# Two-layer graph network, 32 graphs of 256 nodes: message layers with both graphs of a pair in the partitions, two running maxima, and norms' sums on ScalarE

**Profiler page.** How to read it: one execution, slowest core, us unless ns; L and a number is a source line. 1 busy time by engine, 2 the same in 40 slices (tenths; PEclk the granted TensorE clock), 3 DMA queues, 4 the chain that set the end, 5 groups by cost and what they waited for, 6 DMA issues and landing times.

```text
span 703.0 us, 16676 instructions
## 1 busy us (share of the span) xinstructions
PE 634.8 (90%) x5883; PEld 438.1 (62%) x5885; DVE 594.9 (85%) x687; ACT 474.4 (67%) x944; POOL 371.3 (53%) x677
## 2 busy tenths in 40 slices
PE   6897999999999999999999999999999999998891
PEld 4565666666666666766666676666667666665551
DVE  5889898889899998989899898989988898998901
ACT  2565668677776877777686777767776776767511
POOL 3143526455464656546455664555566455545464
PEclk8899999999999999999999999999999999999997
DMA  3100000000100101010000100000010001000001
GB/s 93 39 20 21 2 20 21 20 20 21 28 19 2 27 21 28 20 28 21 7 21 21 28 21 28 20 27 3 20 28 21 27 21 28 2 9 1 10 0 22
DMA packets 22345, 14.61 MB, mean 21 GB/s; under 512 B 11768, under 2 KB 22138, under 8 KB 22266
## 3 DMA queue, kind: packets, MB, share of 16 engines
q1 hardware_dynamic: 20902, 13.26, 7.0%
q10 hardware_dynamic: 1364, 0.30, 0.2%
HBM read 11.46 MB, written 2.10 MB: 19 GB/s over the span
## 4 chain that ended last, share of the span: by engine, by line
PE 68%; DVE 21%; ACT 5%; issue 4%; ACTq 1%; POOL 1%; DVEq 0%; POOLq 0%
PE main_ps L509 26%; DVE ext L872 20%; PE pool_ps L488 6%; PE pool_ps L500 5%; PE pool_ps L598 4%; PE pool_ps L549 4%; PE pool_ps L584 3%; PE pool_ps L458 3%; PE pool_ps L551 3%; PE pool_ps L550 3%; PE pool_ps L564 2%; PE pool_ps L571 2%; PE pool_ps L478 1%; ACT onehot L718 1%; ACT u_p L734 1%
## 5 line engine op out<-in xcount | busy, mean ns | idle before, releaser
L872 DVE TENSOR_TENSOR ext<-main_ps,ext 128x1024 f32<-128x1024 f32 x384 | 469.8, 1224 | 63.9 <-PE main_ps L509 51.7
L509 PE MATMUL main_ps<-onehot,tab_t 32*128 32x256 f32 x3328 | 243.8, 403 | 16.0 <-DVE ext L872 11.9
L509 PEld LDWEIGHTS main_ps<-onehot,tab_t 32*128 32x128 f32 x3328 | 149.8, 184 | 79.7 <-DVE ext L872 42.8
L718 ACT ACTIVATE onehot<-pool_ps,mbias 128x512 f32<-128x512 f32 (+1 forms) x224 | 142.9, 653 | 39.3 <-PE pool_ps L500 39.1
L500 PE MATMUL pool_ps<-adjt_all,match 128*128 128x256 bf16 x448 | 83.7, 280 | 8.7 <-ACT onehot L718 4.1
L488 PE MATMUL pool_ps<-ident,table 128*128 128x128 f32 x416 | 72.7, 288 | 20.8 <-ACT n_parts L761 10.9
L669 ACT ACTIVATE tab_t<-pool_ps 128x512 f32<-128x512 f32 (+1 forms) x128 | 65.8, 520 | 35.3 <-PE pool_ps L488 35.2
L488 PEld LDWEIGHTS pool_ps<-ident,table 128*128 128x128 f32 x416 | 46.2, 141 | 54.4 <-ACT onehot L718 18.9
L884 DVE TENSOR_TENSOR table<-table,c_val 128x104 f32<-128x104 f32 (+3 forms) x128 | 74.6, 583 | 5.3 <-ACT c_val L669 4.5
L500 PEld LDWEIGHTS pool_ps<-adjt_all,match 128*128 128x128 bf16 x448 | 30.2, 98 | 50.5 <-issue 21.1
L1147 POOL TENSOR_TENSOR r_h<-n_parts,rz 128x256 f32<-128x256 f32 x16 | 11.8, 737 | 82.6 <-ACT n_parts L761 82.6
(11 more groups left out here) (134 smaller groups left out, 1010.4 us busy)
## 6 DMA issues: line engine op xcount, KB each, us to landing
adj_f<-in_adj_tr SPq DMA_DIRECT2D x32, 256.0 KB, 3.1
x_t<-in_x_tr SPq DMA_DIRECT2D x32, 64.0 KB, 2.1
out<-y_out SPq DMA_DIRECT2D x16, 128.0 KB, 3.0
match<-in_match SPq DMA_DIRECT2D x1, 448.0 KB, 4.4
w_ext<-in_w_post ACTq DMA_DIRECT2D x2, 48.0 KB
w_ms<-in_w_post ACTq DMA_DIRECT2D x2, 48.0 KB
ident<-in_ident SPq DMA_DIRECT2D x1, 64.0 KB
w_sum<-in_w_post ACTq DMA_DIRECT2D x1, 48.0 KB
```

The source lines that it names most:

```text
L509: return pe.matmul(main_ps[:, at:at + N], tab_t[b][rows, i * P:(i + 1) * P], onehot[i // 2][rows, t * N:(t + 1) * N], start=True, stop=True)
L718: act.activation(onehot[d][:, 0:n], pool_ps[:, c:c + n], ACT.Relu, bias=mbias[:]).then_inc(emptied, 1)
L872: dve.tensor_tensor(ext[b][:], main_ps[:, c:c + 2 * BANK], ext[b][:], ALU.max).then_inc(folded, 1)
```

**Timings so far.**

| what | before |
|---|---|
| time, median of 3 runs | 706.8 us (703.68 to 708.16) |
| time of the profiled execution; its span | 705.08 us; 703.0 us |
| PE, DVE, ACT, POOL busy in the span | 634.8, 594.9, 474.4, 371.3 us |
| PE, DVE, ACT, POOL busy from 340 to 640 us | 280.86, 267.58, 219.82, 167.80 us |
| granted TensorE clock from 340 to 640 us | 1.00 |
| PE busy in the last 23 us | 7.96 us |

**Task.**

```python
def pna(x, adj, W_pre, b_pre, W_post, b_post):            # layer 0
    h_mod = concat([x_i, x_j]) @ W_pre + b_pre            # for every pair (i, j) of nodes
    deg = adj.sum(-1); mean = (adj * h_mod).sum(j) / deg
    std = sqrt(relu((adj * h_mod**2).sum(j) / deg - mean**2) + 1e-5)
    mx, mn = max and min of h_mod over the neighbours j
    m = concat([mean, mx, mn, std]); log_deg = log(deg + 1)
    return concat([x, m, m * log_deg / 4.86, m * 4.86 / log_deg]) @ W_post + b_post
def ggnn(h, A, ...):                                      # layer 1
    m = relu(relu(h @ W1 + b1) @ W2 + b2)
    msg = relu(A @ m)
    r, z = sigmoid(...); n = tanh(i_n + r * h_n)          # gates from msg and h
    return (1 - z) * n + z * h
x = layernorm(x + pna(x, adj, ...)); x = layernorm(x + ggnn(x, adj, ...))
```

**Change tried.**

- FIRST copies two tiles of each graph (0 and 1) into two accumulators, the halves of a wider `ext`. FOLD takes 11 tiles and not 12, alternating between the halves, and EXT has a third maximum, of the two halves.
- The message layers hold one graph in partitions 0 to 63 and the other in 64 to 127: two transposes for four, products for the two graphs in different parts of the array, biases of the second layer by a product with ones.
- One square root for a pair, for two before.
- The sums of both norms come from ScalarE's `accum_out`, four instructions each; VectorE's reductions and its centring are gone, and GpSimd centres.
- Each result leaves in two stores, not one. Some weights are loaded later.
- All step tables have new numbers, with an order of its own for the first and the last pair.

```diff
+def in_order(steps):
+    def place(n, j):
+        middle, first_, last_ = steps[n]
+        return SPAN * j + (first_ if j == 0 else last_ if j == NPAIR - 1 else middle)
+    pairs = [(n, j) for j in range(NPAIR) for n in steps]
+    return [(n, Pair(j)) for n, j in sorted(pairs, key=lambda p: place(*p))]
...
+FOLDS = [tuple((i,) for i in range(2, NT))] * 2
+COPIES = [(0, 1)] * 2
+HALF = GT * N
...
+def copies_through(q, b, n):
+    return q(N_COPIES, sum(map(len, COPIES[:b])) + n + 1)
+def read_by(s):
+    j, r = divmod(s, 2 * SLOTS)
+    b, i = divmod(r, SLOTS)
+    if i in COPIES[b]:
+        return 0, copies_through(Pair(j), b, COPIES[b].index(i))
+    return Pair(j)(2 * N_FOLDS, b * N_FOLDS + fold_of(b, i) + 1), 0
...
-        ext = [sb(f"ext{i}", [P, GT * N]) for i in range(2)]
+        ext = [sb(f"ext{i}", [P, 2 * GT * N]) for i in range(2)]
...
             def h_transpose(q, c, past):
-                for t in range(TB):
-                    i = pe.transpose(pool_ps[0:D, c + t * P:c + (t + 1) * P], h[:, t, :], ident[:])
+                for nh in range(H):
+                    i = pe.transpose(pool_ps[:, c + nh * P:c + (nh + 1) * P],
+                                     h[:, 2 * nh:2 * nh + 2, :].rearrange("p g d -> p (g d)"), ident[:])
...
             def m1_product(q, c, past):
-                pe.matmul(pool_ps[0:D, c:c + TB * P], w1_s[D:P, :], mh[D:P, :], start=True, stop=True
-                          ).then_inc(filled, 1)
+                for b in range(2):
+                    rows = slice(b * D, (b + 1) * D)
+                    i = pe.matmul(pool_ps[rows, c:c + N], w1_s[rows, :], mh[rows, b * N:(b + 1) * N],
+                                  start=True, stop=True)
...
             def m2_product(q, c, past):
-                for t in range(TB):
-                    i = pe.matmul(pool_ps[:, c + t * D:c + (t + 1) * D], m1_t[:, t * P:(t + 1) * P], w2_s[:],
-                                  start=True, stop=True)
+                for nh in range(H):
+                    o = pool_ps[:, c + nh * P:c + (nh + 1) * P]
+                    pe.matmul(o, m1_t[:, nh * P:(nh + 1) * P], w2_s[:], start=True, stop=False)
+                    i = pe.matmul(o, ones_p[:], b_parts[:, 4 * D:6 * D], start=False, stop=True)
...
             def message(q, c, past):
-                for b in range(2):
-                    for half in range(H):
-                        for n, part in enumerate(parts):
-                            i = pe.matmul(pool_ps[0:D, c + b * N:c + (b + 1) * N],
-                                          top(part[:, b * H + half, :]).rearrange("p n two -> p (n two)"),
+                for half in range(H):
+                    for n, part in enumerate(parts):
+                        for b in range(2):
+                            i = pe.matmul(pool_ps[(1 - b) * D:(2 - b) * D, c:c + N],
+                                          top(part[:, 2 * half + b, :]).rearrange("p n two -> p (n two)"),
                                           adj_of(q, b)[:, half, :],
...
-            def std_out(q, b):
+            def std_out(q):
...
-                act.wait_ge(stat, q(2 * STATS, b * STATS + 7))
+                act.wait_ge(stat, q(2 * STATS, STATS + 7))
                 act.activation(m_s[:, :, D:2 * D], var_c[:], ACT.Sqrt, bias=eps_col[:]).then_inc(std_s, 1)
...
-                copy(ext[b][:], main_ps[:, c:c + 2 * BANK]).then_inc(taken, 1)
+                copy(ext[b][:, half * HALF:(half + 1) * HALF], main_ps[:, c:c + 2 * BANK]).then_inc(taken, 1)
...
             def h_out(q, k, c):
-                copy(mh[D:P, :], pool_ps[0:D, c:c + TB * P]).then_inc(emptied, 1)
+                copy(mh[0:D, 0:N], pool_ps[0:D, c:c + N])
+                copy(mh[D:P, N:2 * N], pool_ps[D:P, c:c + N]).then_inc(emptied, 1)
...
             def h_squares(q):
-                act.activation(squares_h[:], y_h[:], ACT.Square, scale=D ** -0.5).then_inc(squares_h_s, 1)
+                for t in range(TB):
+                    i = act.activation(squares_h[:, t, :], y_h[:, t, :], ACT.Square, scale=D ** -0.5,
+                                       accum_out=stats_h[:, 0, t:t + 1])
+                i.then_inc(squares_h_s, 1)
...
+            def o_mean(q):
+                for t in range(TB):
+                    i = act.activation(squares_o[:, t, :], y_o[:, t, :], ACT.Copy, scale=-1.0 / D,
+                                       accum_out=stats_o[:, 0, t:t + 1])
+                i.then_inc(mean_s, 1)
...
-                dve.tensor_tensor(ext[b][:], main_ps[:, c:c + 2 * BANK], ext[b][:], ALU.max).then_inc(folded, 1)
+                tiles = [stream(q, b, i) for i in FOLDS[b][k]]
+                at = [main_slot(n) for n in tiles]
+                into = ext[b][:, k % 2 * HALF:(k % 2 + 1) * HALF]
+                read = [main_ps[:, c:c + HALF] for c in at] + [into]
...
+                dve.tensor_tensor(into, read[0], read[1], ALU.max).then_inc(folded, 1)
...
             def extrema(q, b, i):
                 if i == 0:
+                    dve.wait_ge(folded, q(2 * N_FOLDS, (b + 1) * N_FOLDS))
+                    dve.tensor_tensor(ext[b][:, 0:HALF], ext[b][:, 0:HALF], ext[b][:, HALF:2 * HALF], ALU.max
+                                       ).then_inc(halved, 1)
+                elif i == 1:
...
-            def h_variance(q):
-                dve.tensor_reduce(stats_h[:, 0, :], squares_h[:], AX_X, ALU.add).then_inc(var_h_s, 1)
...
-                    dve.tensor_reduce(stats_o[:, 0, :], y_o[:], AX_X, ALU.add).then_inc(centred_s, 1)
...
-                    dve.scalar_tensor_tensor(centred[:], columns(stats_o[:, 0, :]), -1.0 / D, y_o[:],
-                                             ALU.mult, ALU.add).then_inc(centred_s, 1)
...
-                dve.tensor_reduce(stats_o[:, 1, :], squares_o[:], AX_X, ALU.add).then_inc(var_o_s, 1)
...
+            def centre(q):
...
+                pool.tensor_tensor(centred[:], y_o[:], columns(stats_o[:, 0, :]), ALU.add).then_inc(centred_s, 1)
```

More of the change, by code:

```diff
@@ L93 @@
[L93 to L97, removed]
@@ new lines @@
+    ("TABLE", 1, 3): (-569.73, -587.38, -567.61), ("FOLD", 0, 0): (-569.55, -580.40, -567.06),
+    ("TABLE", 1, 4): (-568.78, -587.24, -562.76), ("FOLD", 0, 1): (-568.33, -575.45, -560.69),
+    ("FOLD", 0, 2): (-567.94, -574.40, -555.75), ("FOLD", 0, 3): (-567.04, -573.55, -547.99),
+    ("FOLD", 0, 4): (-566.95, -571.36, -544.44), ("FOLD", 0, 5): (-563.25, -570.07, -542.32),
+    ("FOLD", 0, 6): (-563.18, -568.81, -542.14), ("FOLD", 0, 7): (-562.52, -568.01, -542.14),
+    ("FOLD", 0, 8): (-560.53, -566.42, -540.91), ("FOLD", 0, 9): (-559.05, -565.42, -540.20),
@@ new lines @@
+    ("FOLD", 0, 10): (-558.50, -563.60, -539.52), ("EXT", 0, 0): (-555.52, -563.31, -538.14),
+    ("FOLD", 1, 0): (-553.35, -560.63, -532.86), ("FOLD", 1, 1): (-552.51, -558.45, -524.03),
+    ("FOLD", 1, 2): (-552.29, -557.80, -523.34), ("FOLD", 1, 3): (-550.68, -555.10, -522.37),
+    ("EXT", 0, 1): (-549.85, -561.85, -521.26), ("FOLD", 1, 4): (-545.86, -552.25, -520.95),
+    ("FOLD", 1, 5): (-544.08, -551.08, -506.11), ("EXT", 0, 2): (-543.79, -558.89, -413.13),
+    ("FOLD", 1, 6): (-541.71, -548.92, -485.23), ("FOLD", 1, 7): (-541.10, -539.27, -484.50),
@@ L129, in before @@
         return Pair(self.j - 1)
[L132 to L144, removed]
+def in_order(steps):
[4 more added lines that the diff above has]
+    return [(n, Pair(j)) for n, j in sorted(pairs, key=lambda p: place(*p))]
+POOL_STEP = {(n, q.j): k for k, (n, q) in enumerate(in_order(POOL_STEPS))}
 def pool_step(q, name, b=0, t=0):
@@ L182, in main_slot, with fold_of @@
     return s % 3 * 2 * BANK
-def folds_before(s):
-    return s - (s + SLOTS - 1) // SLOTS
+FOLDS = [tuple((i,) for i in range(2, NT))] * 2
+COPIES = [(0, 1)] * 2
+N_FOLDS = len(FOLDS[0])
+N_COPIES = sum(map(len, COPIES))
+HALF = GT * N
+def fold_of(b, i):
+    return next(k for k, tiles in enumerate(FOLDS[b]) if i in tiles)
+def copies_through(q, b, n):
[6 more added lines that the diff above has]
+    return Pair(j)(2 * N_FOLDS, b * N_FOLDS + fold_of(b, i) + 1), 0
 def burst_of(s):
@@ L230, in build @@
         w1_s = sb("w1_s", [P, D])
-        b1_s = sb("b1_s", [D, 1])
-        w2_s = sb("w2_s", [D + 1, D])
-        w_gru = sb("w_gru", [P, 4 * D])
+        b1_s = sb("b1_s", [P, 1])
+        w2_s = sb("w2_s", [P, 2 * D])
+        w_gru = [sb(f"w_gru{i}", [P, 4 * D]) for i in range(2)]
         gru_raw = sb("gru_raw", [96, 2, 2, D])
[L235 to L238, removed]
+        b_gru = sb("b_gru", [1, 6 * D])
+        b_res = sb("b_res", [1, 2, 6 * D])
+        b_row = sb("b_row", [1, 3, 6 * D], BF16)
+        b_parts = sb("b_parts", [P, 6 * D], BF16)
         ones_p = sb("ones_p", [P, P], BF16)
+        blank = sb("blank", [P, 2])
         zero = sb("zero", [P, 1])
@@ L396, in _ @@
             sp.dma_start(adj_f[1][:], adj_tr[1].rearrange("(h p) n -> p h n", p=P)).then_inc(adj_ld[1], 16)
+            sp.wait_ge(v_pre, 2)
+            for b in range(2):
```

(114 more changed lines are left out.)

168 lines of the change are left out of this document (84 added, 84 removed), and 26 rows, old and new, of tables (GPSIMD_STEPS, POOL_STEPS).

**Outcome.** Change in run time: +0.6%.

| what | before | after |
|---|---|---|
| time, median of 20 runs each, same chip | 705.91 us (703.0 to 712.0) | 710.62 us (705.78 to 713.58) |
| span of the profiled execution | 703.0 us | 707.7 us |
| PE, DVE, ACT, POOL busy in the span | 634.8, 594.9, 474.4, 371.3 us | 624.4, 567.3, 520.4, 389.2 us |

The ratio after to before is 1.006, with a 95% interval of 1.0039 to 1.0081: the change made the kernel a little slower, although TensorE has 10.4 us less to do and VectorE 27.6 us less.

A forecast was written before the change was run, and what follows sets the result against it. The prediction took TensorE (94% busy) and VectorE (89%), handing three PSUM slots back and forth, to bound the kernel. Both falling about 1.7 us in each of 16 pairs gives 27 us: 680 us forecast, range 660 to 702.

The forecast's parts named there:

- The step that failed: First and last pairs: their own order may gain a few us, or longer ScalarE steps in the tail lose them.
- VectorE, -1.7 us a pair: VectorE in each pair: folds against new maxima trade to zero; dropping four norm instructions relieves it by 1.7 us.
- The third maximum: VectorE, in the last maxima of each graph: two new 1,024-wide maxima a pair, estimated at 1.2 us each.
- The folds: VectorE: two folds fewer per pair give back 2.4 us, about what the new maxima cost.
- The four norm instructions: VectorE, in the norms: removing four instructions of about 0.41 us each saves 1.7 us a pair.
- TensorE, -1.5 to -2 us a pair: TensorE in the message layers: half the transposes and side-by-side products save about 1.5 to 2 us of 3.1 a pair.
- ScalarE, +3 us a pair: ScalarE, from copies and small sums: busy time rises from 29.7 to about 33 us of 40, still off the chain.
- The strongest case against: ScalarE's 3 us more delay TensorE, gaps grow 2 us a pair, time about 712 us; chance of slower 0.10.
- The sum: Whole kernel: TensorE and VectorE both fall about 1.7 us a pair, gaps unchanged, so 16 pairs save 27 us.

**Why the prediction was wrong.**

The prediction was 680 us (660 to 702): a gain of 27 us from 16 pairs that each get 1.7 us cheaper. Measured were 710.62 us against 705.91. The gain per pair was right in kind and nearly in size; the prediction failed at the ends of the run.

- **The step that failed: "Head and tail may gain a few us by their own order, or lose them to longer ScalarE steps in the tail."** Measured by the start of each pair's last maximum, the first pair came 7.0 us later than before (69.73 against 62.73 us) and the interval of the last pair grew from 38.35 to 54.10 us. Together that is 22.75 us, against 17.9 us that the pairs between gained. The prediction weighed the ends as a few us, had no term for TensorE's clock there, and multiplied the steady saving by all 16 pairs.
- **The main cause is that both ends of the run lose more than the middle gains.** In the profiles the head is 7.0 us longer than before, and the tail, from pair 14's last maximum to the end, 15.6 us (89.6 against 74.0: the last pair's interval, less 0.2 us behind it). Of these 22.6 us the runs assign 4.85 in the head and 6.8 in the tail to TensorE's clock, about 2 in the head and 2.3 in the tail to order and new work, and leave 6.5 of the tail open. Most terms rest on one trace each: with the same steady order of the last pair, two traces had tails of 87.3 and 84.5 us.
- **One edit gives the gain back, but not by order alone.** With the orders of the first and last pair undone, and all else of the change kept, the kernel took 699.29 us. That is 11.3 us under the kernel after, and 0.988 of the kernel before (0.9815 to 0.9938). Keeping one of the two orders gave 705.2 us (the last pair's) and 706.4 us (the first pair's). In the profile with both undone, pair 0's last maximum stood at 63.11 us, but the clock from 20 to 60 us was 0.96 there and 0.74 in the kernel after; the same steady order ended pair 0 at 71.13 us in a trace with a clock of 0.67. Of the tail the undone orders gave back only 2.3 us (87.3 us are left). So 13.3 us of the tail are lost under either order, and with 0.4 us in the head they took the 19.2 us that the 14 intervals between gained (566.2 to 547.0 us) down to 5.5 in the span.
- **About half of the ends' loss is TensorE's clock.** Three kernels with the same order of the first pair ended that pair at 64.88, 69.73 and 73.57 us where the granted clock from 20 to 60 us was 0.96, 0.74 and 0.61. So of the 7.0 us in the head about 2.2 are order and new work, and 4.85 go with the half clock (1.2 GHz). In the tail, with one order for all pairs, the clock from 630 to 660 us was 0.61 to 0.71; filling two of TensorE's waits with products of zeros held it at 1.00 (2.4 GHz) and took 6.8 us off the tail (87.3 to 80.55 us). At half clock a burst of 16 selections takes 2.09 us and not 1.15. In the kernel after, and with one order for all pairs, TensorE had waited 1.1 to 1.9 us at a time around the drops; a single wait of 1.52 us, at 54.8 us in the kernel before, brought none. The Trainium skill, page "TensorE: Matmul & The Clock Gate", section "Part 1: The HAM clock gate", says that the clock follows how busy the engine has recently been, and that the slow start varies from run to run. These runs agree: the drops came at such waits, and one order of the first pair ran at three clocks. The same section of the Trainium skill puts the cost of the slow start below 1% of a typical kernel's span. Here the head of one order differed by 8.7 us between three traces, which is 1.2% of the span and more than the measured difference of 4.7 us.
- **The last pair's own order shifts its loss more than it makes it.** It makes the interval to the last maximum 11.3 us longer than the steady order does (54.1 against 42.8 us) and what follows 9.0 us shorter (35.5 against 44.5). The last halving maximum of graph 0 was placed 11.6 us after its input was ready (667.5 against 655.9 us), and TensorE stood 3.62 us for it. With that one step moved up, the interval fell by 3.8 us, but the tail only by 1.8 and the median by 3.4, to 707.24 us, within the spread of both kernels.
- **VectorE, -1.7 us a pair: right in sum, and two terms off that cancel.** Its busy time fell by 27.6 us, 1.72 a pair. The third maximum costs 1.336 us and not 1.2. The folds gave more than two instructions: their time, overlap counted once, fell from 469.8 to 419.3 us, 3.16 a pair, since two folds in a row, now into alternating halves, fill 2.36 us where they filled 2.48. So folds and new maxima together gain 0.48 us a pair where zero was predicted. The four norm instructions had taken 26.5 us, 1.66 a pair, as expected. Against that, the table steps and the last maxima take 7.2 us more than before (74.6 to 77.7 and 13.4 to 17.5 us), 0.45 a pair, which the prediction did not have.
- **TensorE, -1.5 to -2 us a pair: the kind right, the size a little under.** In the steady stretch it is 94% busy in both kernels with a period of 40.58 and 39.22 us, so its work fell by 1.3 us a pair; the message product alone gave 1.14 (39.2 to 20.9 us in 16 pairs).
- **ScalarE, +3 us a pair "still off the chain": the size right (about 3.0: 191.13 and 217.51 us busy in 260 us), the place wrong.** Its share of the chain of waits rose from 5% to 22%. The strongest case against, that ScalarE's longer steps widen TensorE's gaps by 2 us a pair, did not happen: the gaps stayed at 2.5 and 2.4 us a pair, and the period fell. That its 712 us lies near the measured time is a coincidence.
- **The sum** counted 16 x 1.7 = 27 us. The period fell by 1.36, and only the intervals between the ends gained, 17.9 us in 14. That shortfall of 9 us alone would have left the time within the range; the ends took it out.

What stays open: with one order for all pairs and the tail's clock held, the tail is still 6.5 us longer than before's. The rows suggest two things, and no run tested them: GpSimd in its fixed order does steps of earlier pairs before the last pair's `y_h` (from the start of ScalarE's last copy `u_p` to the end of `y_h` it is 7.0 us, in the kernel before 3.4), and the sums are on ScalarE (the last norm takes 5.6 us, in the kernel before 4.4). Why the clock of the head differs between executions of one order, whether the own order makes the low clock more likely, and which part of the change gives the steady gain are open too.

**What to carry to other kernels.**

A saving per step counted here for the steady intervals only. In a pipelined kernel with fixed orders, forecast the fill and the drain as terms of their own, and read them from the start of one marker instruction in the first, second, last but one and last step. Where the order of the ends is changed together with the work, try the steady order at the ends first: one line gave back 11 us here. Before that gain is put down to the order, compare TensorE's granted clock in the first and last 60 us of both traces: at half clock every burst of selections took 2.09 us here and not 1.15, and the two orders differed by 0.8 to 1.8 us in the head once the clock was the same. Products of zeros into a bank that is about to be overwritten held the clock at 1.00 through two waits of the tail in the one trace taken.

**What the runs showed of the hardware that was not expected.**

- A sum by ScalarE's accumulator is two instructions: the function on 64 columns (0.261 us) and a read of the accumulator (0.206 us). They overlap, and four sums start 0.24 us apart; the last norm, with two such passes, takes 5.5 us in the kernel after and 4.4 before.
- Two running maxima in a row into different halves of a tile fill 2.36 us, into the same tile 2.48 us, though one takes 1.22 us either way. In the first case the program makes each wait for the one before the last, in the second for the last.
- One order of the first pair ended anywhere from 64.9 to 73.6 us by the clock it got; another one, at 63.1, 64.1 and 71.1 us (clock 0.96, 0.96 and 0.67). Twenty executions of the kernel after took 705.78 us at a mean clock of 0.967 and 713.58 at 0.951, at the extremes. The spread of the head is more than the whole difference under study.
